# Routed tiles' inner rows: transposed on TensorE, or through DRAM and VectorE's block transpose

**Trace summary.** How to read it: one execution, slowest core, us unless ns; L and a number is a source line. 1 busy time by engine, 2 the same in 40 slices (tenths; PEclk the granted TensorE clock), 3 DMA queues, 4 the chain that set the end, 5 groups by cost and what they waited for, 6 DMA issues and landing times.

```text
span 1015.9 us, 18893 instructions
## 1 busy us (share of the span) xinstructions
PE 955.8 (94%) x5143; PEld 829.2 (82%) x5144; DVE 513.1 (51%) x1038; ACT 302.4 (30%) x629; POOL 409.1 (40%) x276
## 2 busy tenths in 40 slices
PE   6999999799679994999999999999999999999998
PEld 5774555588668994899999999999999999989887
DVE  5545445798576542333333333333333333346997
ACT  4441223354312220233333333333333333332221
POOL 1100002653016777055525553555555531007771
PEclk9999999899689997999999999999999999999999
DMA  6669942345537867343545555435554322238993
GB/s 217 229 218 394 388 179 88 115 155 178 177 87 267 288 236 203 141 164 115 173 144 170 170 170 170 169 129 176 170 177 170 114 83 83 83 102 231 299 286 119
DMA packets 118415, 183.57 MB, mean 181 GB/s; under 512 B 13552, under 2 KB 70896, under 8 KB 115696
## 3 DMA queue, kind: packets, MB, share of 16 engines
q1 hardware_dynamic: 104480, 103.76, 31.7%
q0 software_dynamic: 13904, 79.44, 22.5%
HBM read 111.85 MB, written 71.30 MB: 180 GB/s over the span
## 4 chain that ended last, share of the span: by engine, by line
PE 72%; DVE 9%; issue 5%; DMA 5%; POOL 5%; ACT 2%; SPq 1%; DVEq 0%; ACTq 0%; POOLq 0%
PE ps L829 12%; PE ps L831 12%; PE ps L830 12%; PE ps L850 7%; PE ps L852 6%; PE ps L851 6%; POOL xslot_d L484 5%; PE ps L674 4%; PE ps L735 3%; PE ps L746 3%; DMA xslot_d<-scat,sloti 2%; DVE res L1205 2%; DMA gate_d<-gate_out 1%; PE ps L712 1%; SPq L360 1%
## 5 line engine op out<-in xcount | busy, mean ns | idle before, releaser
L829 PE MATMUL ps<-whi,xhi 128*128 (+1 forms) x896 | 301.4, 336 | 16.3 <-DVE xlo L1075 15.9
L831 PE MATMUL ps<-whi,xlo 128*128 (+1 forms) x896 | 291.2, 325 | 0.0
L830 PE MATMUL ps<-wlo,xhi 128*128 (+1 forms) x896 | 290.8, 325 | 0.0
L829 PEld LDWEIGHTS ps<-whi,xhi 128*128 128x128 f32 x896 | 170.8, 191 | 17.1 <-issue 17.1
L830 PEld LDWEIGHTS ps<-wlo,xhi 128*128 128x128 f32 x896 | 171.7, 192 | 0.0
L831 PEld LDWEIGHTS ps<-whi,xlo 128*128 128x128 f32 x896 | 170.2, 190 | 0.0
L1059 DVE TENSOR_TENSOR hx<-ps,sg 128x352 f32<-128x352 f32 x112 | 58.6, 524 | 186.3 <-ACT sg L637 186.2
L1081 DVE TENSOR_TENSOR hlo<-ps,hhi 128x384 fp32r<-128x384 f32 x112 | 62.4, 557 | 172.2 <-ACT hhi L651 171.9
L637 ACT ACTIVATE sg<-ps 128x352 f32<-128x352 f32 x112 | 52.1, 465 | 313.3 <-PE ps L831 313.3
L850 PE MATMUL ps<-whi,hhi 128*128 (+1 forms) x333 | 133.1, 400 | 3.0 <-DVE hlo L1081 2.9
L852 PE MATMUL ps<-whi,hlo 128*128 (+1 forms) x333 | 131.8, 396 | 0.0
(11 more groups left out here) (153 smaller groups left out, 1257.6 us busy)
## 6 DMA issues: line engine op xcount, KB each, us to landing
raw<-wexp_in POOLq DMA_DIRECT2D x18, 2176.0 KB, 9.6
xslot_d<-zero SPq DMA_DIRECT2D x10, 2048.0 KB, 20.9
xg<-xslot_d SPq DMA_DIRECT2D x320, 64.0 KB, 2.1
yslot_d<-ysb SPq DMA_DIRECT2D x80, 256.0 KB, 2.1
xg<-xn_d SPq DMA_DIRECT2D x128, 64.0 KB, 2.8
xq<-x_in SPq DMA_DIRECT2D x16, 256.0 KB, 3.1
gate_d<-gate_out SPq DMA_DIRECT2D x16, 256.0 KB, 2.7
gin<-gate_d SPq DMA_DIRECT2D x16, 256.0 KB, 2.8
```

Of the source, the lines that this page charges most:

```text
L829: pe.matmul(ps[:, 2 + m, 0:INTER], xh, wh, start=(k == 0), stop=False)
L830: pe.matmul(ps[:, 2 + m, 0:INTER], xh, wl, start=False, stop=False)
L831: mm = pe.matmul(ps[:, 2 + m, 0:INTER], xl, wh, start=False, stop=(k == KT - 1))
```

**Timings so far.**

| | us |
|---|---|
| median of 3 runs | 1014.39 (1010.44 to 1015.73) |
| the profiled execution | 1017.48 |
| its span in the trace | 1015.9 |
| PE busy | 955.8 (94%) |
| DVE busy | 513.1 (51%) |
| ACT busy | 302.4 (30%) |
| POOL busy | 409.1 (40%) |
| TensorE's share of the chain that ended last | 72% |

**Computes.**

```python
# 16 experts, 4 per token, inner width 352; two shared slices of 352 that every token passes
h = silu(einsum('td,eid->eti', xt, W1)) * einsum('td,eid->eti', xt, W3)
expert_out = einsum('eti,edi->etd', h, W2)
y = einsum('etd,te->td', expert_out, combine)
z = silu(xt @ Ws1.T) * (xt @ Ws3.T) @ Ws2.T
out = y + z
```

**Modification.** Only the 80 routed tiles are changed in how `h` is turned. VectorE's multiply writes `h` into `hq`, in four groups of 88 columns, each padded to 96. SyncE stores `hq` to a DRAM tensor `hrow_d` (runs of 384 B) and loads it back as `hz` (runs of 1,536 B), with each group on its own 32 partitions; VectorE's block transpose writes the turned rows to bank 4. The host lays the routed experts' down weights out in the matching order of rows. As the tile's rows come out permuted, the store of `ysb` puts them back. TensorE's step becomes: down product of tile s-2, up product of tile s+1; ScalarE's evacuation of the down product, its store and the adds of the last phase move one tile later too. Separately, the weights lie in DRAM in 8 runs of 2,176 B per partition in place of one of 17,408 B. The shared tiles keep TensorE's transposes.

```diff
+            def put_h(t, r, turn):
+                p = r % 2
+                sp.wait_ge(h_ready, NT + t + 1)
+                sp.dma_start(hrow_d[p].rearrange("q t n -> t q n"), hq[:, p, :].rearrange("t (q n) -> t q n", q=NQ)).then_inc(h_put[p], 16)
+
+            def get_h(t, r, turn):
+                p = r % 2
+                sp.wait_ge(h_put[p], 16 * (2 * turn + r // 2 + 1))
+                sp.dma_start(hz[:, p, :], hrow_d[p].rearrange("q (i c) n -> (q i) (c n)", c=NQ)).then_inc(h_got[p], 16)
...
-                sp.dma_start(rows(yslot_d, t), ysb[:, p, :]).then_inc(y_stored[p], 16)
+                sp.dma_start(rows(yslot_d, t).rearrange("(i c) n -> c i n", c=NQ), ysb[:, p, :]).then_inc(y_stored[p], 16)
...
-            stream(sp, [(NR, True, (load_tile(NT, xslot_d), store_y, None), None),
-                        (NT, False, (load_tile(NT + NR, xn_d), None, store_out), None)], (XG, -1, -3), XG)
+            stream(sp, [(NR, True, (put_h, store_y, get_h, load_tile(NT, xslot_d), None), None),
+                        (NT, False, (None, None, None, load_tile(NT + NR, xn_d), store_out), None)], (0, -2, 0, XG, -4), XG)
...
-                pool.dma_start(raw[:, p, :], wexp[bass.ds(o + 2, 1), :, :].rearrange("a p n -> p (a n)")).then_inc(raw_loaded[p], 16)
+                pool.dma_start(raw[:, p, :].rearrange("p (a n) -> p a n", a=WRUN), wexp[bass.ds(o + 2, 1), :, :, :].rearrange("e a p n -> p (e a) n")).then_inc(raw_loaded[p], 16)
...
-            stream(act, [(NR, True, (x_high(NT), silu_g(NT), y_evac, h_high(NT)), None),
-                         (NT, True, (x_high(NT + NR), silu_g(NT + NR), None, h_high(NT + NR)), None)], (1, 0, -1, 0), 2)
+            stream(act, [(NR, True, (x_high(NT), silu_g(NT), h_high(NT), y_evac), None),
+                         (NT, True, (x_high(NT + NR), silu_g(NT + NR), h_high(NT + NR), None), None)], (1, 0, -1, -2), 2)
...
-            stream(pe, [(NR, True, (down(NT, routed), tr_h(NT), up(NT, routed)), load_words),
-                        (NT, True, (down(NT + NR, last), tr_h(NT + NR), up(NT + NR, last)), None)], (-1, 0, 1), XG)
+            stream(pe, [(NR, True, (None, down(NT, routed), up(NT, routed)), load_words),
+                        (NT, True, (tr_h(NT + NR), down(NT + NR, last), up(NT + NR, last)), None)], (-1, -2, 1), XG)
...
+            def h_spread(t, r, turn):
+                p = r % 2
+                dve.wait_ge(silu, NT + t + 1)
+                if type(t) is not int or t >= 2:
+                    dve.wait_ge(h_put[p], 16 * (2 * turn + r // 2))
+                dve.tensor_tensor(hq[:, p, :].rearrange("p (q n) -> p q n", q=NQ)[:, :, 0:INTER // NQ],
+                                  ps[:, 3, 0:INTER].rearrange("p (q n) -> p q n", q=NQ),
+                                  sg[:, :].rearrange("p (q n) -> p q n", q=NQ), ALU.mult).then_inc(h_ready, 1)
+
+            def h_turn(t, r, turn):
+                p = r % 2
+                dve.wait_ge(h_got[p], 16 * (2 * turn + r // 2 + 1))
+                dve.wait_ge(h_lo, NT + t)
+                dve.transpose(ps[:, 4, 0:IC * P], hz[:, p, :].rearrange("p (c k j) -> p k c j", c=NQ, k=IC)).then_inc(h_tr, 1)
...
-            stream(dve, [(NR, True, (x_turn(NT), None, x_low(NT), None, h_mult(NT), None, None, h_low(NT), None), None),
-                         (NT, False, (x_turn(NT + NR), combine(0), x_low(NT + NR), combine(1), h_mult(NT + NR), add_last, combine(2),
-                                      h_low(NT + NR), combine(3)), None)], (2, 0, 1, 0, 0, -1, 0, 0, 0), XG)
+            dve.wait_ge(hq_pad, 1)
+            stream(dve, [(NR, True, (x_turn(NT), None, x_low(NT), None, h_spread, h_turn, None, None, h_low(NT), None), None),
+                         (NT, False, (x_turn(NT + NR), combine(0), x_low(NT + NR), combine(1), h_mult(NT + NR), None, add_last, combine(2),
+                                      h_low(NT + NR), combine(3)), None)], (2, 0, 1, 0, 0, -1, -2, 0, -1, 0), XG)
```

More of the change, by code:

```diff
@@ L27 @@
 IC = 3
+HQ = IC * 32
 N_SHARED = 2
@@ L39 @@
 PIECE = WCOL // NT
+WRUN = 8
 LN_EPS, GN_EPS = 1e-5, 1e-3
@@ L237, in xattn_moe @@
         packed = sb3("packed", [1, NR // XG], I32)
+        hz = sb3("hz", [P, 2, NQ * HQ], F32)
+        hq = sb3("hq", [P, 2, NQ * HQ], F32)
         ps = psum("ps", [P, 8, 512], F32)
@@ L244, in xattn_moe @@
         xslot_d = nc.dram_tensor("xslot_d", [NR * P, D], F32, kind="Internal").ap()
+        hrow_d = nc.dram_tensor("hrow_d", [2, NQ, P, HQ], F32, kind="Internal").ap()
         yslot_d = nc.dram_tensor("yslot_d", [NR * P, D], F32, kind="Internal").ap()
@@ L283, in xattn_moe @@
         mm2 = sem("mm2")
+        hq_pad = sem("hq_pad")
+        h_put, h_got = ([sem(f"{n}{p}") for p in range(2)] for n in ("h_put", "h_got"))
         y_out = sem("y_out")
@@ L425, in _ @@
             pool.wait_ge(s1_tr, XR + NT)
-            pool.dma_start(raw[:, 0, :], wexp[0, :, :]).then_inc(raw_loaded[0], 16)
+            pool.dma_start(raw[:, 0, :].rearrange("p (a n) -> p a n", a=WRUN), wexp[0].rearrange("a p n -> p a n")).then_inc(raw_loaded[0], 16)
             def diagonals(h, p, half):
@@ L468, in _ @@
             pool.wait_ge(wo_low, KT)
-            pool.dma_start(raw[:, 1, :], wexp[1, :, :]).then_inc(raw_loaded[1], 16)
+            pool.dma_start(raw[:, 1, :].rearrange("p (a n) -> p a n", a=WRUN), wexp[1].rearrange("a p n -> p a n")).then_inc(raw_loaded[1], 16)
             pipeline(pool, NT, [(0, affine)], ramp=0)
             pool.wait_ge(first_lo, NT)
-            pool.dma_start(raw[:, 0, :], wexp[2, :, :]).then_inc(raw_loaded[0], 16)
+            pool.dma_start(raw[:, 0, :].rearrange("p (a n) -> p a n", a=WRUN), wexp[2].rearrange("a p n -> p a n")).then_inc(raw_loaded[0], 16)
+            pool.wait_ge(zeroed, 16 * (NR // 8))
+            pool.memset(hq[:, :, :], 0.0).then_inc(hq_pad, 1)
             pool.wait_ge(rt_slots, 1)
-            pool.wait_ge(zeroed, 16 * (NR // 8))
             for t in range(NT):
@@ L488, in _ @@
             pool.wait_ge(first_lo, 2 * NT)
-            pool.dma_start(raw[:, 1, :], wexp[3, :, :]).then_inc(raw_loaded[1], 16)
+            pool.dma_start(raw[:, 1, :].rearrange("p (a n) -> p a n", a=WRUN), wexp[3].rearrange("a p n -> p a n")).then_inc(raw_loaded[1], 16)
             pool.wait_ge(w13_ready, 2)
@@ L816, in fn @@
                     p = r % 2
-                    a, need = which(t, 2 + r)
+                    a, need = which(t, XG - 1 + (r + 3) % XG)
                     pe.wait_ge(x_lo, base + t + 1)
@@ L1057, in fn @@
                     dve.wait_ge(silu, base + t + 1)
-                    dve.wait_ge(h_tr, base + t)
+                    if base == 0 or type(t) is not int or t:
+                        dve.wait_ge(h_tr, base + t)
                     dve.tensor_tensor(hx[:, 0:INTER], ps[:, 3, 0:INTER], sg[:, :], ALU.mult).then_inc(h_ready, 1)
@@ L1254, with spread, padded, pieces @@
     gn = np.stack([inputs["L0_xattn_gn_gamma"], inputs["L0_xattn_gn_beta"]])
-    def pieces(w1, w3, w2):
+    def spread(w2):
+        quarter = np.zeros((NQ, HQ, D), w2.dtype)
+        quarter[:, :INTER // NQ] = w2.T.reshape(NQ, INTER // NQ, D)
+        return quarter.reshape(NQ, IC, Q, D).transpose(1, 0, 2, 3).reshape(IC * P, D)
+    def padded(w2):
+        return np.concatenate([w2.T, np.zeros((IC * P - INTER, D), w2.dtype)])
+    def pieces(w1, w3, down):
         def blocked(w):
@@ L1260, in pieces @@
         up = np.stack([blocked(w1), blocked(w3)], axis=2)
-        down = np.zeros((IC * P, D), w2.dtype)
-        down[:INTER] = w2.T
         return np.concatenate([up.transpose(1, 0, 2, 3).reshape(P, W13),
@@ L1267 @@
     s1, s3, s2 = (np.asarray(inputs[f"L0_ffn_Ws{n}"]) for n in (1, 3, 2))
-    shared = [pieces(s1[i * INTER:(i + 1) * INTER], s3[i * INTER:(i + 1) * INTER], s2[:, i * INTER:(i + 1) * INTER])
+    shared = [pieces(s1[i * INTER:(i + 1) * INTER], s3[i * INTER:(i + 1) * INTER], padded(s2[:, i * INTER:(i + 1) * INTER]))
               for i in range(N_SHARED)]
-    wexp = np.stack([shared[0]] + [pieces(w1[e], w3[e], w2[e]) for e in range(E)] + [shared[1]])
+    wexp = np.stack([shared[0]] + [pieces(w1[e], w3[e], spread(w2[e])) for e in range(E)] + [shared[1]])
+    wexp = wexp.reshape(NW, P, WRUN, WCOL // WRUN).transpose(0, 2, 1, 3)
     tables, qdecay = constants()
```

**Outcome.** Change in run time: +30.1%.

| | before | after |
|---|---|---|
| median of 10 runs, us | 1014.52 (1010.44 to 1017.69) | 1320.35 (1314.34 to 1323.59) |
| ratio | 1 | 1.3013 (95% interval 1.2983 to 1.3043) |
| span of the profiled execution, us | 1015.9 | 1320.9 |
| TensorE (PE) busy | 955.8 us (94%) | 1028.1 us (78%) |

The account below looks back on a forecast made before the run. The prediction took TensorE to bound the routed stream: 23 us gained, 10 lost and some for the longer fill gave about 1000 us, range 980 to 1026, with faster at 0.66, the same 0.12, slower 0.22.

Parts of the forecast that it names:

- That TensorE binds the stream: Routed stream: TensorE never rests, busy in all of 700 to 800 us, so work taken from it shortens the stream.
- taking its transposes out: Routed tiles, TensorE: removing three transposes saves 0.25 to 0.33 us a tile, 20 to 26 us over 79 tiles.
- the longer fill: Routed stream: some time lost to a longer fill, counted in the net without a size.
- SyncE's chain: SyncE, each routed tile: store, landing, load and input loads take 5.5 us against a tile of 5.95, just fitting.
- A deadline of 8.5 us: Round trip of `h`, beside TensorE: from the multiply to the down product two steps later, about 8.5 us.
- 0.5 to 1 us lost for each of 14 weight loads: Routed stream while expert weights load: landings stretch to 10 us at worst, costing about 10 us in all.
- shorter weight runs would let small packets in sooner: Expert weight loads: shorter runs let small packets in sooner; no separate size given.
- The way to the other side: SyncE's in-line wait for the store's landing makes 6.6 us a tile, binding the stream: 1042 us; slower 0.22.

**Why the prediction was wrong.**

The main cause of the 306 us is the new form of the store of the down product: its pattern has the four interleaved row groups outermost. It lands in 7.1 us in place of 2.1, and the load of `h`, queued behind it on SyncE, lands in 6.9 us where it lands in 2.6 behind a plain store. With that store alone put back to its plain form, 128 rows in order (which leaves the rows permuted), the kernel took 1070.7 us in place of 1320.4; with the same permuting store cut into four of 32 partitions each, 1112.3.

- **That TensorE binds the stream, and that taking its transposes out is worth 20 to 26 us:** right. With the plain store, and with only an eighth of each expert's weights loaded so that the loads stop delaying it, the median tile takes 6.0 us where it took 6.2, and the stream from its first store to its last 469.0 us where it took 495.8: 27 us gained. About 5 us of it go to the longer fill that the forecast named without a price (the first store comes at 420.7 us in place of 415.6), and the kernel took 997.5 us against 1013.1: 16 us net (20 us between the two profiled executions, 1015.9 and 995.9 us).
- **SyncE's chain (store of `h`, landing, load, four input loads) at 5.5 us, from a landing of 2.1 us, perhaps 3 for the short runs:** this step failed. The short runs were not the matter: with the plain store they land in 2.2 us (to DRAM) and 2.6 us (back). The forecast never priced the third edit in that queue, the permuted rows of the store of the down product, and took the landings from the store's old form. In the changed kernel that store landed in 7.1 us, the load of `h` behind it in a median of 6.9 and the store of `h` in 4.9.
- **A deadline of 8.5 us for the round trip of `h`, beside TensorE:** this failed with it. The forecast took the round trip as one that starts at the multiply. But the orders of three engines tie the tiles together: the load of `h` is issued after the older tile's store, that waits for ScalarE's evacuation, that stands behind the split of the turned rows, and those behind the landing of the load before. A landing of 6.9 us plus 2.5 us of the rest is 9.4 us a tile, and the stream runs at that pace (median step 9.5 us) whatever TensorE does.
- **0.5 to 1 us lost for each of 14 weight loads, 10 us in all:** far too small. The plain store with full weights took 1070.7 us and with an eighth of them 997.5: 73 us, or 5.2 us for each of the 14 loads that were cut. While 2.2 MB of weights move, the load of `h` lands in up to 10.2 us, against at most 4.2 with an eighth. No run bears out that shorter weight runs would let small packets in sooner: with the weights back in one run of 17,408 bytes the changed kernel took 1324.3 us, the same. Since the interleaved store sets the pace there, this does not tell whether the shorter runs add to the 73 us or take from them; that stays open.
- **The way to the other side, that SyncE's wait for a landing binds the stream, 1042 us:** the right kind, the wrong size. With the load of `h` issued ahead of the down product's store this very chain (store of `h`, landing, load, store, four input loads) bound the stream at 8.9 us a tile, not 6.6, and the kernel took 1292.6 us. In the change as it was made it did not bind: between 500 and 1100 us SyncE waited for the landing of the store of `h` in 5 of 59 tiles, 30 us in all, but for ScalarE's evacuation in all 59, 279 us.

As steps from one run to the next the loss is 16 us gained, 73 lost to landings while weights load and 250 lost to the interleaved store. That these make up the 306 measured is no check, since each step starts where the last one ends; the first two hang on one single run.

The Trainium skill, "DMA: Bandwidth & Descriptors", section "Why a DMA increments its semaphore by 16 and not by 1", says that a transfer is spread over the largest number of DMA engines, at most 16, that divides the slowest dimension of both its patterns, so that by it a slowest dimension of 4 uses 4 engines. The trace agrees: the interleaved store's semaphore goes up four times as its data lands, that of a plain store sixteen times, and three quarters of the load's packets pass at once while a quarter, which is 4 engines' share of 16, waits until the store is through. Four stores with 32 rows outermost and the same bytes brought the load behind them back from 6.9 to 2.5 us. The trace does not name the engine of a packet, so the number 4 rests on these two counts.

**What to carry to other kernels.**

Price every transfer that shares an issue queue with a new round trip, also one whose edit looks like mere bookkeeping; the same permuted store cost 14.5 us where the transfers behind it had four tiles of lead and 250 us where one of them had none. Before a transfer to DRAM and back is put inside a loop, follow it through the program order of each engine that touches it until the path closes, and sum that loop with landings under the heaviest traffic of the stage, not with the median. To permute rows, cut the transfer so that each piece has many partitions outermost, as the four stores did here; their three further issues still cost 42 us in a loop without slack. Letting the reader of the rows permute them is another way, which no run here priced. And even with the rows left in the wrong order and full weights the changed kernel took 1070.7 us: a round trip whose landing stretches to 10 us while weights load cost more than the transposes that it replaced.

**What the runs showed of the hardware that was not expected.**

- A 256 KB store from 128 partitions, with its DRAM side seen as 4 x 32 rows, took 0.59 us to issue in place of 0.37 and 7.1 us to land in place of 2.1, and a 192 KB load right behind it on the same queue landed in 6.9 us in place of 2.6: three quarters of its packets passed at once, the last quarter only behind the store. In the old stream it took the landings of the input loads from 2.0 to 4.0 us.
- GpSimd's issue of one weight load grew from 0.55 to 0.90 us as its runs went from one to eight a partition, and the load, in the changed kernel, from a median of 10.3 to 11.2 us.
- TensorE's clock followed its idle time. In the changed kernel TensorE stood idle from about 705.6 to 711.8 us; the table of that stretch (from:to and length in us, busy time of PE, PEld, DVE, ACT, POOL with counts, granted clock, DMA share, GB/s) shows the clock fall and rise again:

```profile
706.00:708.00 2.00, 0.00 (x0) 0.00 (x0) 0.00 (x0) 0.00 (x0) 2.00 (x1) 1.00 0.78 247
708.00:710.00 2.00, 0.00 (x0) 0.00 (x0) 0.39 (x1) 0.00 (x0) 1.69 (x1) 0.83 0.29 101
710.00:712.00 2.00, 0.18 (x1) 0.19 (x2) 1.34 (x3) 0.00 (x0) 0.00 (x0) 0.50 0.51 168
712.00:714.00 2.00, 2.00 (x7) 2.00 (x8) 0.59 (x1) 0.05 (x1) 0.00 (x0) 0.50 0.56 162
714.00:716.00 2.00, 2.00 (x8) 2.00 (x8) 1.50 (x3) 1.42 (x3) 0.00 (x0) 0.50 0.27 71
716.00:718.00 2.00, 2.00 (x13) 1.96 (x13) 0.36 (x1) 0.02 (x1) 0.00 (x0) 0.97 0.52 96
```

The granted clock of 0.50 is the lower level, 1.2 GHz; up matmuls then start 0.29 us apart where they start 0.16 apart at 2.4 GHz. So a stall can cost more than its own length where TensorE is the one that is waited for afterwards; no run prices that by itself.
